# Linear attention block with a soft tree: VectorE masks the scores with a minimum, GpSimd splits the turned output, the projections are filled in another order

## What was changed

The scores are masked by one VectorE instruction that reads PSUM and writes SBUF: the minimum of score and limit, where the limit is 0 in the masked positions and the largest float elsewhere (scores are never negative). The copy by ScalarE and the two selects by GpSimd for each unit are gone. The low part of the turned output is subtracted by GpSimd in place of VectorE. The fills take other slots: xT in units 0 and 1 of a block, V1 in units 0 to 2 and the first piece already in unit 7 of the block before, the gates in units 2 and 6. VectorE takes its work in the order of the fills in every unit, the normalisation of the block after next is done in unit 7 and not in unit 0, and the residual is added in four pieces in units 2 and 6. The diff is cut where only semaphore counts change.

```diff
...
 EPS_ATTN = 1e-6
 EPS_NORM = 1e-5
+LARGEST = 3.4028234663852886e38
...
     head, tail = [], []
-    if p == 0:
-        head, tail = [("V1", 0, g)], [("V1", 1, g)]
-    if p in (1, 2):
+    if g == 0 and p < HALF - 1:
+        head, tail = (([("V1", 0, 0)], [("V1", 1, 0)]), ([("xT", 0, 1)], [("V1", 2, 0)]),
+                      ([("V1", 3, 0)], [("xT", 1, 1)]))[p]
+    elif p < 2:
+        head = [("xT", p, g + 1)] if more else []
         tail = [("V1", p + 1, g)]
-        if more:
-            head = [("xT", p - 1, g + 1)]
-    if p in (3, 4):
+    elif p == 2:
+        head = [("V1", 3, g)]
+        tail = [("gate", 0, g + 1)] if more else []
+    elif p in (3, 4):
         head = [("leaf", p - 3, g)]
-        if more:
-            tail = [("V0", p - 3, g + 1)]
-    if p in (5, 6) and more:
-        head, tail = [("gate", p - 5, g + 1)], [("V0", p - 3, g + 1)]
+        tail = [("V0", p - 3, g + 1)] if more else []
+    elif p == 5 and more:
+        head = [("gate", 0, 1)] if g == 0 else []
+        tail = [("V0", 2, g + 1)]
+    elif p == 6 and more:
+        head, tail = [("V0", 3, g + 1)], [("gate", 1, g + 1)]
+    elif p == PAIRS - 1 and more:
+        head = [("V1", 0, g + 1)]
...
+        limit = sb("limit", [P, D])
...
         def o_turned(p):
-            place = gate if p < HALF else xn
+            place = gate if p < 2 else xn
             return place[:, 2 * (p % 2):2 * (p % 2) + 2].rearrange("p c n -> p (c n)").bitcast(U16)\
...
                 g, p = divmod(n, PAIRS)
                 sp.wait_ge(o_apart, units_by_dma(n))
-                if p == HALF and g + 1 < BLOCKS:
+                if p in (2, 3) and g + 1 < BLOCKS:
...
                 if p == 0 and g:
                     store(g - 1)
+                if p == PAIRS - 1 and g + 2 < BLOCKS:
+                    sp.wait_ge(x_consumed, CH * (g + 1))
+                    load_block(g + 2)
                 if by_dma(n):
                     turn_output(n)
                 if n + 3 < UNITS:
                     turn_keys(n + 3)
-                if p == 2 and g + 2 < BLOCKS:
-                    sp.wait_ge(x_consumed, g + 1)
-                    load_block(g + 2)
             store(BLOCKS - 1)
...
                                pattern=[[-1, P]], channel_multiplier=1).then_inc(ident_ready, 1)
             pool.memset(minus_half[:, :], -0.5).then_inc(pool_step, 1)
+            pool.memset(limit[:, :], LARGEST).then_inc(limit_step, 1)
+            pool.wait_ge(limit_step, 1)
+            for a in range(2):
+                part = limit[a * D:(a + 1) * D]
+                pool.affine_select(out=part, in_=part, compare_op=ALU.is_ge, fill=0.0, base=0,
+                                   pattern=[[1, D]], channel_multiplier=-1).then_inc(limit_step, 1)
+            pool.wait_ge(limit_step, 3)
...
             pool.wait_ge(pool_step, 3)
-            def mask(n):
-                pool.wait_ge(s_copied, n + 1)
-                for a in range(2):
-                    part = aT[a * D:(a + 1) * D, n % 2].rearrange("p h c q -> p (h c) q")
-                    pool.affine_select(out=part, in_=part, compare_op=ALU.is_ge, fill=0.0, base=0,
-                                       pattern=[[0, 2 * CH], [1, D]], channel_multiplier=-1).then_inc(a_masked, 1)
-                pool.wait_ge(a_masked, 2 * n + 2)
-            def residual(g):
+            def residual(g, c):
                 if g:
                     pool.wait_ge(y_stored, STORES * g)
                 pool.wait_ge(x_loaded[g % 2], LOADS * (g // 2 + 1))
-                pool.tensor_tensor(y_buf[:, :, :], x_in[:, g % 2],
-                                   y_bias[:, 0].unsqueeze(1).to_broadcast([P, CH, hid]), ALU.add)\
-                    .then_inc(x_consumed, 1)
+                pool.tensor_tensor(y_buf[:, c], x_in[:, g % 2, c], y_bias[:, 0], ALU.add).then_inc(x_consumed, 1)
+                pool.wait_ge(x_consumed, CH * g + c + 1)
...
                 pool.tensor_tensor(left, src[:, :, 0:n], right, ALU.subtract).then_inc(leaf_step, 1)
+            RESIDUAL_AT = {2: (0, 1), PAIRS - 2: (2, 3)}
             FIRST_LEVELS = {0: range(0, 5), 1: range(5, 7), 2: range(7, depth)}
...
-            mask(0)
+            def low_of_turned(n):
+                g, p = divmod(n, PAIRS)
+                pool.wait_ge(oT_hi, n + 1)
+                pool.tensor_tensor(oT[:, 1, p], o_full[:, 1, p], oT[:, 0, p].bitcast(F32), ALU.subtract)\
+                    .then_inc(o_low, 1)
+                pool.wait_ge(o_low, units_by_dma(n))
             gates(0)
             pool.wait_ge(leaf_step, 1)
             take_apart(2)
             for n in range(UNITS):
                 g, p = divmod(n, PAIRS)
-                if p == 0 and g + 1 < BLOCKS:
-                    inverse_deviation(g + 1)
-                    pool.wait_ge(rstd_ready, 2 * g + 4)
-                if n + 1 < UNITS:
-                    mask(n + 1)
+                if n == 0:
+                    inverse_deviation(1)
+                    pool.wait_ge(rstd_ready, 4)
                 if by_dma(n):
                     take_output_apart(n)
                 if n + 2 < UNITS:
                     put_together(n + 2)
                 if n + 3 < UNITS:
                     take_apart(n + 3)
-                if p == 1:
-                    residual(g)
-                    pool.wait_ge(x_consumed, g + 1)
+                if n and by_dma(n - 1):
+                    low_of_turned(n - 1)
+                for c in RESIDUAL_AT.get(p, ()):
+                    residual(g, c)
                 if n in FIRST_LEVELS:
...
                     pool.wait_ge(o_turned_in, 16 * units_by_dma(n))
                     for l in range(depth):
+                        if l == 4 and g + 2 < BLOCKS:
+                            inverse_deviation(g + 2)
+                            pool.wait_ge(rstd_ready, 2 * g + 6)
                         level(l, g + 1)
...
                 act.activation(oT[:, 0, p], o_full[:, 1, p], ACT.Copy).then_inc(oT_hi, 1)
-            def copy_scores(n):
-                act.wait_ge(s_filled, n + 1)
-                act.activation(aT[:, n % 2].rearrange("p h c q -> p h (c q)"), s_pair[:, :, 0:CH * D],
-                               ACT.Copy).then_inc(s_copied, 1)
...
             split_high("wo0")
             exponential(("K", 1, 0))
-            copy_scores(0)
             split_high("wo1")
             exponential(("Q", 1, 0))
             copy_keys(("kT", 1, 0))
             exponential(("K", 2, 0))
             for n in range(UNITS):
-                if n + 1 < UNITS:
-                    copy_scores(n + 1)
                 turned = n and by_dma(n - 1)
...
                     dve.wait_ge(filled[bank_of["tree", 1, 0]], count_of["tree", 1, 0])
+                if g > 1:
+                    dve.wait_ge(o_whole, units_by_dma((g - 1) * PAIRS - 2))
                 for c in range(CH):
...
                    .then_inc(drained[bank_of[name]], 1)
-            def values_first(fills, p):
-                if p not in (2, PAIRS - 2):
-                    return fills
-                return [f for f in fills if f[0] not in ("Q", "V0", "V1", "oT", "kT")] + \
-                    [f for f in fills if f[0] in ("V0", "V1")] + \
-                    [f for f in fills if f[0] in ("Q", "oT", "kT")]
...
             def output(name):
                 i = name[1]
-                dve.wait_ge(x_consumed, name[2] + 1)
+                dve.wait_ge(x_consumed, CH * (name[2] + 1))
                 dve.wait_ge(filled[bank_of[name]], count_of[name])
                 dve.tensor_tensor(y_buf[:, 2 * i:2 * i + 2], psum_of(name).rearrange("p (c d) -> p c d", d=hid),
                                   y_buf[:, 2 * i:2 * i + 2], ALU.add)\
                    .then_inc(drained[bank_of[name]], 1)
-            def low_of_turned(n):
-                g, p = divmod(n, PAIRS)
-                dve.wait_ge(oT_hi, n + 1)
-                dve.tensor_tensor(oT[:, 1, p], o_full[:, 1, p], oT[:, 0, p].bitcast(F32), ALU.subtract)\
-                   .then_inc(o_low, 1)
+            def mask(n):
+                dve.wait_ge(s_filled, n + 1)
+                dve.tensor_tensor(aT[:, n % 2],
+                                  s_pair[:, :, 0:CH * D].rearrange("p h (c q) -> p h c q", q=D),
+                                  limit[:, :].unsqueeze(1).unsqueeze(1).to_broadcast([P, 2, CH, D]), ALU.min)\
+                   .then_inc(a_masked, 1)
...
             split_low(dve, "wo1", split_lo)
             carry(0)
+            dve.wait_ge(limit_step, 3)
+            mask(0)
             phi(("Q", 1, 0))
             phi(("K", 2, 0))
             for n in range(UNITS):
                 g, p = divmod(n, PAIRS)
+                if n + 1 < UNITS:
+                    mask(n + 1)
                 norm(n)
                 if n + 1 < UNITS:
                     carry(n + 1)
-                if p == 0 and g + 1 < BLOCKS:
-                    normalise(g + 1)
-                fills = [name for name, _ in unit_fills(g, p, BLOCKS)]
```

(64 more changed lines are left out.)

## What the kernel has to compute

```python
xn = _layernorm(x)                       # over the 256 features, eps 1e-5
# attention: 16 heads of 64
Q = elu(xn @ Wq + bq) + 1;  K = elu(xn @ Wk + bk) + 1;  V = xn @ Wv + bv
def step(carry, qkv):                    # causal, over the 2048 positions
    KV, Ks = carry
    KV = KV + einsum('bhd,bhe->bhde', ki, vi)
    Ks = Ks + ki
    num = einsum('bhd,bhde->bhe', qi, KV)
    den = einsum('bhd,bhd->bh', qi, Ks)
    return (KV, Ks), num / (den[..., None] + 1e-6)
attn = out @ Wo + bo
# tree of depth 8: 255 gates, 256 leaves
gate = sigmoid((xn @ tree_Wq.T) @ routers.T)
leaf_prob = product of gate or 1 - gate along each path
tree = (leaf_prob @ leaf_values) @ Wout_w.T + Wout_b
```

## The kernel as it stood

| | us | share of the span |
|---|---|---|
| median of 3 executions | 1221.74 (1218.72 to 1222.03) | |
| profiled execution | 1219.74 | |
| its span | 1218.0 | |
| TensorE (PE) busy | 1161.8 | 95% |
| its weight loads (PEld) | 996.0 | 82% |
| VectorE (DVE) busy | 836.1 | 69% |
| GpSimd (POOL) busy | 804.3 | 66% |
| ScalarE (ACT) busy | 681.0 | 56% |

### Its profile

How to read it: one execution, slowest core, us unless ns; L and a number is a source line. 1 busy time by engine, 2 the same in 40 slices (tenths; PEclk the granted TensorE clock), 3 DMA queues, 4 the chain that set the end, 5 groups by cost and what they waited for, 6 DMA issues and landing times.

```text
span 1218.0 us, 48108 instructions
## 1 busy us (share of the span) xinstructions
PE 1161.8 (95%) x21233; PEld 996.0 (82%) x21233; DVE 836.1 (69%) x2186; ACT 681.0 (56%) x990; POOL 804.3 (66%) x951
## 2 busy tenths in 40 slices
PE   5899999999999999999999999999999999999986
PEld 4789788887878879778897888878788797888866
DVE  4775875858677585876858667585876758767482
ACT  3563674737557374673737547374673746647371
POOL 3586667667666676766667676676666667676571
PEclk9999999999999999999999999999999999999998
DMA  7143532525344252533524435252452625335251
GB/s 233 20 80 52 86 68 54 91 52 89 60 65 90 45 97 50 89 63 55 93 49 90 58 62 98 45 89 54 84 68 57 94 45 89 63 57 77 55 71 36
DMA packets 271298, 87.54 MB, mean 72 GB/s; under 512 B 250721, under 2 KB 269424, under 8 KB 271088
## 3 DMA queue, kind: packets, MB, share of 16 engines
q1 hardware_dynamic: 271088, 84.46, 39.0%
HBM read 14.43 MB, written 8.39 MB: 19 GB/s over the span
## 4 chain that ended last, share of the span: by engine, by line
PE 63%; DVE 18%; ACT 6%; DMA 5%; issue 4%; POOL 3%; SPq 1%; POOLq 0%; ACTq 0%; DVEq 0%
PE w_pair L811 17%; PE s_pair L811 11%; PE s_pair L826 9%; PE o_pair L826 9%; PE s_pair L893 5%; PE o_pair L947 4%; DVE snaps L732 4%; DVE qT L659 3%; PE o_pair L933 3%; DVE oT L697 3%; DVE v_aug L668 3%; DVE xn L645 2%; DMA k_turned<-k_planes 2%; PE kv_pair L906 2%; ACT ex L522 2%
## 5 line engine op out<-in xcount | busy, mean ns | idle before, releaser
L406 POOL TENSOR_SCALAR_AFFINE_SELECT aT<-aT 64x512 f32<-64x512 f32 x256 | 171.7, 671 | 264.6 <-ACT aT L562 254.9
L562 ACT ACTIVATE aT<-s_pair 128x512 f32<-128x512 f32 x128 | 76.5, 598 | 382.6 <-PE s_pair L893 382.6
L811 PE MATMUL w_pair<-xnT,wk 128*128 128x512 f32 x768 | 212.1, 411 | 2.2 <-ACT k_tok L535 2.2
L811 PE MATMUL s_pair<-xnT,wq 128*128 128x512 f32 x756 | 201.1, 401 | 0.6 <-DVE o_tok L709 0.3
L732 DVE TENSOR_TENSOR snaps<-kv_pair,snaps 128x65 f32<-128x65 f32 x768 | 173.4, 226 | 26.4
L467 POOL COPY k_tok<-k_turned 128x1024 uint16<-128x1024 uint16 x126 | 171.4, 1361 | 22.7 <-POOL ffn_tok L459 14.6
L811 PE MATMUL w_pair<-wv,xnT 128*128 128x512 f32 x654 | 170.0, 395 | 0.0
L525 ACT ACTIVATE ex<-ex 128x512 f32<-128x512 f32 x256 | 161.9, 633 | 8.1
L449 POOL COPY k_planes<-kT 128x1024 uint16<-128x1024 uint16 x126 | 132.7, 1053 | 49.2 <-issue 26.5
L811 PEld LDWEIGHTS w_pair<-xnT,wk 128*128 128x128 f32 x768 | 134.3, 188 | 34.4 <-ACT k_tok L535 2.7
L811 PEld LDWEIGHTS s_pair<-xnT,wq 128*128 128x128 f32 x756 | 135.1, 188 | 27.0 <-DVE o_tok L709 2.4
(11 more groups left out here) (117 smaller groups left out, 2076.6 us busy)
## 6 DMA issues: line engine op xcount, KB each, us to landing
x_in<-in_L_attn_x_dram SPq DMA_DIRECT2D x16, 256.0 KB, 3.1
x_in<-in_L_attn_x_dram SPq DMA_DIRECT2D x32, 128.0 KB, 3.2
out_dram<-y_buf SPq DMA_DIRECT2D x32, 128.0 KB, 1.7
out_dram<-y_buf SPq DMA_DIRECT2D x64, 64.0 KB, 2.3
k_turned<-k_planes SPq DMA_TRANSPOSE x126, 3.2
stage<-in_L_attn_Wv_dram SPq DMA_DIRECT2D x2, 512.0 KB, 7.8
stage<-in_L_attn_Wk_dram SPq DMA_DIRECT2D x2, 512.0 KB, 10.0
stage<-in_L_attn_Wq_dram SPq DMA_DIRECT2D x2, 512.0 KB, 12.2
```

The lines of the kernel that those rows point to most:

```text
L406: pool.affine_select(out=part, in_=part, compare_op=ALU.is_ge, fill=0.0, base=0, pattern=[[0, 2 * CH], [1, D]], channel_multiplier=-1).the ...
L811: last = pe.matmul(dst, l, r, start=i == 0, stop=i == len(steps) - 1)
```

## On the chip

Faster: a run takes 3.2% less time than it did.

The changed kernel takes 1180.23 us (median of 4 executions, 1179.34 to 1182.99), against 1220.23 us for the kernel before beside it. The ratio is 0.9678, with a 95% interval of 0.9651 to 0.9705: 3.2% faster, 40 us less, where 1202 us was forecast and 1187 us was the lower end of the range.

A forecast was written before the change was run, and what follows sets the result against it. The prediction took TensorE to bound the kernel; -15 us from two named waits, -8 us from smaller ones and +3 us from a new tight spot gave about -20 us, so 1202 us, range 1187 to 1220.

The forecast's parts named there:

- At most 33 us can be won: TensorE, two middle blocks: busy 142.9 of 147 us, so only about 4.1 us idle is winnable, some 33 in 16 blocks.
- The two named waits stand behind GpSimd's masks and nearly vanish, -15 us: TensorE's waits of 9.0 us for queries and 8.6 us for keys stand behind GpSimd's masks and nearly vanish, -15 us.
- The smaller ones give 8 us: Smaller TensorE waits, for values at the block's border and for the last low part before y, give -8 us.
- The last low part before y no longer waits: GpSimd's 109 subtractions, about 1.25 us each, come last in the unit, where nothing waits for them before y.
- The prices: VectorE gives up 109 x 0.91 us and gets 128 masks of about 0.68 us; GpSimd's subtractions take about 1.25 each.
- The other side: VectorE's mask ahead of norm and state sums makes queries 0.3 us late in half of 128 units: 1241 us; slower 0.12.
- A new tight spot around unit 5, +3 us: Some new tight spot around the lighter unit 5 of a block returns +3 us.

## Review

### Why the prediction was right in its direction and wrong in its size

**The main cause.** The kernel became 40 us faster (1220.2 to 1180.2 us, ratio 0.9678) since TensorE, which bounds it, no longer stops at four places of each block of 512 tokens (a block has 8 units, 0 to 7, one for each pair of heads). A block takes 70.50 us in place of 73.33, and 15 x 2.83 is 42 us, of which the first block gives 2 back. The schedule does nearly all of it: with the new order of fills, the residual in pieces and the normalisation moved, but copy, selects and low part still on their old engines, the kernel took 1182.8 us against 1219.2 us. Two kinds of stall are behind it. In the first, a VectorE instruction runs beside one of GpSimd and takes 0.9 to 2.1 us longer: the subtraction of the low part (0.68 us by itself) beside GpSimd's residual, and the first instruction of the normalisation (0.40 us by itself) beside GpSimd's copy of the keys. In the second, the piece of values that TensorE reads next is filled last. Where the smallest of the four comes from, 0.25 us in unit 4, was not found. The parts, each put alone into the kernel before, took:

| alone in the kernel before | us | less than before |
|---|---|---|
| residual in four pieces in other units, block loaded later | 1205.1 | 14.1 |
| last values of units 2 and 6 filled ahead of the queries | 1207.3 | 12.5 |
| normalisation in unit 7 | 1207.8 | 12.1 |
| the exchange of engines only | 1205.1 | 14.1 |

| together | us | less than before |
|---|---|---|
| the first three, with the rest of the new order of fills | 1182.8 | 36.4 |
| everything (the change) | 1180.2 | 40.0 |

**"At most 33 us can be won": wrong, and this held the range too high.** The prediction took TensorE's idle time in a window of two blocks of the middle, 4.1 us, for all that could be won. But the change won 2.83 us a block, 5.7 in two. A busy row of TensorE is a union of overlapping matmuls with modelled ends, and a stall shorter than such an end, or one amid a group, stands in it as busy time. Over the whole run, idle time fell by 21.7 us and busy time by 18.9 us, for the same 21233 matmuls. In unit 6 of the kernel before, the products from the carried state and the outer products take 0.52 us more from the start of the outer products to the scores than they do after, and the timeline shows no wait there. By the Trainium skill (Trainium Kernel Development and Optimization, Performance Expectations) matmul busy time is a bad measure of how close a kernel is to its roof, because matmuls are pipelined; the busy time that fell by 18.9 us for the same work agrees. The bound should have been taken by comparing units with the same work: unit 1 took 6.82 us and unit 2, with the same four fills, 8.29.

**"The two named waits stand behind GpSimd's masks and nearly vanish, -15 us": the number came, the mechanism did not.** TensorE's waits for finished queries and for keys fell from 17.6 to 3.4 us. But they fell to 4.5 us with the masks and the copy left where they were and only the schedule changed, so the forecast number was met by luck. Of the 9.0 us for queries 6.2 stood in unit 0, behind the normalisation: with that moved alone, 0.4 us of the 9.0 was left. Most of the wait for keys stood in unit 2, and so did the largest stall, 1.47 us a block; the fill order accounts for 0.56 of it and the overlap of VectorE's subtraction with GpSimd's residual for 0.9. In 11 of 15 blocks the subtraction took 2.25 to 2.83 us and VectorE finished the queries late; in the other 4 the residual took 2.78 to 2.96 us and the keys were late. With the engines exchanged alone the unit fell from 8.29 to 7.40 us, and with the residual moved alone and the masks left on GpSimd to 7.39 us: either takes one partner of the overlap away, and each gave 14 us. With the masks gone, the keys came as late as in a typical block of before (5.35 us after the start of the unit there, 4.98 to 5.60 here), and the unit was 0.8 us shorter. On top of the new schedule the exchange is worth 2.6 us by the medians; the two intervals (0.9651 to 0.9705, 0.9692 to 0.9721) overlap, and a block takes 70.50 us with the exchange and 70.45 without.

**"The smaller ones give 8 us": this term of the sum was mis-sized, and it hid the main part.** It stood for the late values at the block's border and for the last low part, and no term stood for the normalisation. As the named waits gave 14 us, all the rest gave about 26 us, where the sum had -8 and +3. The piece of values that the next outer products read was filled last at two borders in a block, its eviction of 0.68 us came after TensorE needed it, and VectorE's queries came after that; 0.56 us each time. Swapping the fills in units 2 and 6 alone brought unit 6 from 8.34 to 7.79 us and the kernel 12.5 us down. The normalisation, four VectorE instructions that took 2.26 us in most blocks where they take about 1.4 us without an overlap, stood in unit 0 and made its queries late. Moved to unit 7, where VectorE waits for the output's products, it costs nothing; unit 0 fell from 8.42 to 7.80 us and the kernel by 12.1 us.

**"The last low part before y no longer waits": wrong.** The prediction expected GpSimd's subtraction, last in its unit, to hold nothing. TensorE waited for the low part 4 times, 1.8 us in all, before, and 11 times, 1.7 us in all, after; with the engines exchanged alone it waited 13 times, 3.8 us in all, and the unit with the output's products grew by 0.2 us. In the changed kernel that unit takes 21.25 us, and 21.02 us with the engines of before. GpSimd's subtraction takes 1.29 us where VectorE's median was 0.68 us.

**The prices: right, but one mean hid the stall.** The mask takes 0.691 us on VectorE (0.68 forecast), the subtraction 1.287 us on GpSimd (1.25 forecast). VectorE's total was forecast to be close to even, with 99.3 us given up and 88.5 us taken on. But the 0.911 us that the prediction took for VectorE's subtraction was the mean of instructions with a median of 0.682 and a longest of 2.827 us, and in that spread lay the largest stall. The subtraction reads two SBUF operands; the mask reads one from SBUF and one from PSUM. The Trainium skill (GPSIMD Engine Reference, Key points) says that VectorE instructions with two SBUF inputs contend with GpSimd. This case's traces agree: each of the 18 subtractions of before that took over 0.15 us more than the median had a GpSimd instruction beside it, in 11 of them the residual, and the 128 masks of the changed kernel all took 0.68 to 0.69 us.

**The other side did not come.** The risk named was that the mask ahead of the norm makes the queries 0.3 us late in half of the units. Unit 1, with the same work, takes 6.82 us in both kernels, and the other units that kept their fills are as long as before or shorter.

**"A new tight spot around unit 5, +3 us": did not come.** Unit 5 takes 6.39 us; it lost the gates (1.39 us) and nothing was given back.

### What to carry to other kernels

When one engine bounds a loop of known work, time each iteration from the same instruction to the same instruction and compare those with equal work: the spread shows stalls that busy and idle sums hide, and it showed 2.8 us a block here where idle time showed 2.0. Then compare the median and the longest of each group of instructions on the other engines. Where one form takes 0.68 us as a rule and 2.8 at times, look for what runs beside it before anything is moved to another engine: moving either partner in time gave 14 us here, as much as the exchange of engines. And what the next stage reads first has to be filled ahead of what it reads last, by at least its eviction.

Gains that cure the same stall do not add: two changes of 14 us each need not make 28.

### What the runs showed that was not expected

The 32 outer products of 64 x 65 can wait in their midst for the fourth piece of values without a wait in the profile: the group is only 0.92 us long in place of 0.65. And a residual of 2.4 us in one piece, on an engine that is 65% busy, costs nothing measurable by itself; with a VectorE subtraction of two SBUF operands started 0.1 to 0.7 us behind it, that subtraction takes up to 2.8 us in place of 0.68, and unit 2 of each block was 0.9 us longer.
